# A two-layer graph network on one core: counts ten groups ahead, the last chunks held, the last group by tiles

**Profile.** The page is one execution under the profiler, slowest core; times in us unless marked ns, Lnnn a source line. Parts: engine busy times, 40 slices in busy tenths (PEclk is TensorE's granted clock), DMA queues, the critical chain, the costliest instruction groups (busy, mean ns, idle before and its releaser), DMA issues.

```text
span 584.5 us, 14427 instructions
## 1 busy us (share of the span) xinstructions
PE 492.3 (84%) x4288; PEld 395.4 (68%) x4288; DVE 407.1 (70%) x1712; ACT 327.8 (56%) x814; POOL 409.6 (70%) x423
## 2 busy tenths in 40 slices
PE   1299999998998888787877998898998988988991
PEld 0167677776776676566755876685777876867891
DVE  4697767768778867577776677767667777676353
ACT  1276666647656656455655565555555656564325
POOL 6777777777777777777777777777777777776000
PEclk9999999999567885598987888986987997899996
DMA  7623332333323332232333333232332333332003
GB/s 240 160 76 93 77 87 77 87 79 87 93 75 84 82 87 70 78 92 70 88 82 84 81 86 79 76 86 72 79 90 74 85 81 79 86 79 60 1 20 93
DMA packets 74337, 49.05 MB, mean 84 GB/s; under 512 B 53464, under 2 KB 67214, under 8 KB 74126
## 3 DMA queue, kind: packets, MB, share of 16 engines
q0 software_dynamic: 13312, 27.29, 16.6%
q1 hardware_dynamic: 60941, 20.77, 14.4%
HBM read 36.18 MB, written 1.60 MB: 65 GB/s over the span
## 4 chain that ended last, share of the span: by engine, by line
POOL 46%; PE 23%; issue 17%; DVE 8%; DMA 2%; ACT 1%; SPq 1%; DVEq 0%; ACTq 0%
POOL work L776 43%; PE ps L832 6%; PE ps L810 6%; PE ps L847 4%; POOL AT L776 3%; DVE work L909 2%; PE ps L567 1%; DMA work<-in_x,idx 1%; PE ps L822 1%; PE ps L636 1%; PE ps L587 1%; DMA bases<-in_first 1%; DVE work L941 1%; DVE work L899 1%; ACT work L1125 1%
## 5 line engine op out<-in xcount | busy, mean ns | idle before, releaser
L776 POOL DMA_INDIRECT work<-in_x,idx x336 | 329.7, 981 | 103.6 <-issue 101.5
L965 ACT CAST AT<-ps 128x350 f32 x416 | 197.0, 474 | 101.2 <-PE ps L850 63.6
L847 PE MATMUL ps<-work 128*128 128x350 f16 x416 | 141.2, 381 | 18.8 <-ACT AT L965 10.8
L909 DVE TENSOR_SCALAR work<-work 128x350 f16<-128x350 f16 x416 | 109.4, 319 | 22.4 <-PE ps L847 22.0
L832 PE MATMUL ps<-work 128*128 128x39 f32 x672 | 111.3, 323 | 7.2 <-issue 7.1
L832 PEld LDWEIGHTS ps<-work 128*128 128x128 f32 x672 | 104.0, 236 | 16.8 <-issue 11.2
L810 PE MATMUL ps<-AT 128*128 128x128 bf16 (+1 forms) x1575 | 111.5, 232 | 0.0
L941 DVE TENSOR_TENSOR work<-ps,work 128x512 f32<-128x512 f32 x84 | 57.9, 689 | 72.4 <-DMA work<-in_x,idx 72.1
L810 PEld LDWEIGHTS ps<-AT 128*128 128x128 f16 (+1 forms) x1575 | 103.2, 106 | 0.5
L847 PEld LDWEIGHTS ps<-work 128*128 128x128 f16 x416 | 55.9, 134 | 60.9 <-ACT AT L965 33.5
L776 POOL DMA_INDIRECT AT<-in_x,idx x80 | 78.9, 986 | 24.4 <-issue 23.8
(11 more groups left out here) (118 smaller groups left out, 463.8 us busy)
## 6 DMA issues: line engine op xcount, KB each, us to landing
work<-work SPq DMA_DIRECT2D x312, 32.0 KB
work<-in_x,idx POOLq DMA_INDIRECT x336
work<-in_efT SPq DMA_DIRECT2D x52, 64.0 KB
hT<-in_xT SPq DMA_DIRECT2D x1, 1600.0 KB, 11.3
xb<-in_x SPq DMA_DIRECT2D x25, 64.0 KB, 2.3
out<-work SPq DMA_DIRECT2D x6, 256.0 KB
AT<-in_x,idx POOLq DMA_INDIRECT x80
AT<-in_rows SPq DMA_DIRECT2D x1, 512.0 KB, 4.0
```

What stands on the lines that cost most here:

```text
L776: pool.indirect_dma_start(gathered_tile(u, j), None, x, bass.IndirectOffsetOnAxis(idx[:, t:t + 1], 0))\
L847: nc.tensor.matmul(psA[j % 2], own[j], mv[:, j, :], start=True, stop=False, skip_group_check=True).then_inc(mv_used, 1)
L909: nc.vector.tensor_scalar(mv[:, j, :], iota[:, 0:CCOLS], m_key[:, t:t + 1], None, ALU.is_equal).then_inc(mv_done, 1)
L965: nc.scalar.copy(AT[:, :, bass.ds(base[j], CWIN)], psA[j % 2].rearrange("p (a w) -> p a w", w=CWIN)).then_inc(copied, 1)
```

**Old kernel.**

| | us |
|---|---|
| median of three runs (lowest, highest) | 589.29 (587.49, 589.77) |
| the profiled execution's own time | 586.26 |
| its span | 584.5 |
| TensorE matmuls busy | 492.3 (84%) |
| VectorE busy | 407.1 (70%) |
| ScalarE busy | 327.8 (56%) |
| GpSimd busy | 409.6 (70%) |
| mean granted TensorE clock | 0.869 |

**Reference program.**

```
x, src, dst, edge_attr_16        # 3125 nodes x 128, 53125 edges sorted by dst, 16 features an edge
e      = (edge_attr @ We1 + be1) @ We2 + be2
msg    = relu(e + x[src])
pooled = segment_sum(msg, dst)
h      = (1 + eps) * x + pooled
h      = bn(relu(bn(h @ Wm1 + bm1)) @ Wm2 + bm2)
x1     = layernorm(x + h)
out1   = x1 @ W1 + b1
aggr   = segment_sum(x1[src], dst)
out    = layernorm(x1 + out1 + aggr @ W2 + b2)
```

**Modification.** Counts run ahead of the messages: every eighth slot from the 13th group on, ten times, counts two groups, so that the counts are complete ten groups before the end. A slot's room for products follows from how many groups it counts (42, 36 or 24 matmuls for none, one or two). A session may start with 8 pairs and with destinations whose own rows come up to four slots later; its eviction waits for them. The pairs of chunks 5 and 6 are kept out of the sessions and, once all counts are there, are summed in banks that stay open to the end. The last group's rows are added, passed through relu and multiplied tile by tile. The node steps take their bias product first, and the last two blocks' steps and the order of the chunks are written out by hand. The buffer mv of the one-hots is doubled, and the memory for GpSimd's DMA descriptors is set to 8192 bytes a partition. RING_END, up to which eight groups are gathered ahead, now follows the slot in which a group is counted.

```
-LEAST = 12
+LEAST = 8
+LATER = 4
+ROOM = [FILL + 6, FILL, FILL - 12]
+EXTRA_FROM, EXTRA_EACH, EXTRAS = 12, 8, 10
+def counted_in():
+    found, at = [], 0
+    for u in range(GROUPS):
+        n = 2 if u >= EXTRA_FROM and (u - EXTRA_FROM) % EXTRA_EACH == 0 and u < EXTRA_FROM + EXTRAS * EXTRA_EACH else 1
+        found.append(list(range(at, min(at + n, GROUPS))))
+        at = min(at + n, GROUPS)
+    return found
+COUNTED = counted_in()
+COUNT_SLOT = {v: u for u, vs in enumerate(COUNTED) for v in vs}
+HOLD_FROM = COUNT_SLOT[GROUPS - 1] + 1
+HELD = (5, 6)
 def plan():
...
-        room = FILL
-        while room >= PARTS:
+        room = ROOM[len(COUNTED[u])]
+        held = sorted(((d, b) for d, b in left if d // ZONES in HELD and u >= HOLD_FROM
+                       and NODE_SLOT[b] + READY <= u), key=lambda p: p[::-1])[:room // PARTS]
+        fill[u] += [(None, pair) for pair in held]
+        left -= set(held)
+        room -= PARTS * len(held)
+        while room >= PARTS and u < GROUPS - 1:
...
-                there = {c: sorted((d, b) for d, b in left if d in zones(c)
-                                   and max(NODE_SLOT[d], NODE_SLOT[b]) + READY <= u) for c in range(CHUNKS)}
+                there = {c: sorted((d, b) for d, b in left if d in zones(c) and c not in HELD
+                                   and NODE_SLOT[b] + READY <= u and NODE_SLOT[d] + READY <= u + 1 + LATER
+                                   and COUNT_SLOT[last_group(d)] < u) for c in range(CHUNKS)}
...
-RING_END = (FAR - 2) // RING * RING
+RING_END = (COUNT_SLOT[FAR] - 2) // RING * RING
...
-        mv = edge.take(GROUP * CCOLS // 2, F16).rearrange("p (j c) -> p j c", j=GROUP)
+        mv = edge.take(GROUP * CCOLS, F16).rearrange("p (g j c) -> p g j c", g=2, j=GROUP)
...
         def node_y(pe, q, parts=True):
...
+            nc.tensor.matmul(psY[:, 0:D], brow[:, 3, :], brow[:, 0, :], start=True, stop=False)
+            pe.wait_ge(r_done, q + 1)
             for h in range(HALVES):
-                nc.tensor.matmul(psY[:, 0:D], rT[:, h, :], wm2[:, h, :], start=(h == 0), stop=False)
-            nc.tensor.matmul(psY[:, 0:D], brow[:, 2, :], brow[:, 0, :], start=False, stop=True).then_inc(y_done, 1)
+                mm = nc.tensor.matmul(psY[:, 0:D], rT[:, h, :], wm2[:, h, :], start=False, stop=(h == HALVES - 1))
+            mm.then_inc(y_done, 1)
...
     edges_pe:
-                counts(u, (0, 1))
+                for v in COUNTED[u][:1]:
+                    counts(v, (0, 1))
                 if u:
                     sums(u - 1)
-                counts(u, (2, 3))
+                for v in COUNTED[u][:1]:
+                    counts(v, (2, 3))
                 node_pe_counts(pe, u)
+                for v in COUNTED[u][1:]:
+                    counts(v, (0, 1))
+                    counts(v, (2, 3))
...
     edges_dve, the last group:
+                    for j in range(GROUP):
+                        dve.wait_ge(end_rows[j], 16)
+                        nc.vector.tensor_tensor(gathered_tile(u, j), psE[:, j * D:(j + 1) * D], gathered_tile(u, j),
+                                                ALU.add).then_inc(end_sum, 1)
...
+        ORDER = [5, 0, 1, 2, 3, 4, 6]
+        HELD_EARLY = (5, 0, 1, 6)
         def late_pe(pe):
...
+            pe.wait_ge(lo_done, LAST - 1)
+            node_y(pe, LAST - 1)
+            pe.wait_ge(added, GROUPS)
+            pe.wait_ge(copied, TILES)
+            node_z(pe, LAST)
+            some(3, LAST - 1)
+            node_y(pe, LAST)
+            some(1, LAST - 1)
+            node_turn(pe, LAST - 1)
+            some(2, LAST - 1)
+            node_out1(pe, LAST - 1)
+            some(3, LAST - 1)
+            node_turn(pe, LAST)
+            some(2, LAST - 1)
+            node_out1(pe, LAST)
+            some(5, LAST)
             pe.wait_ge(lo_done, BLOCKS)
+            for c in ORDER:
+                add_pairs(pe, rest_of[c] + [(d, LAST) for d in zones(c)]).then_inc(acc_done, 1)
...
-    nc = bacc.Bacc("TRN2", target_bir_lowering=False, num_devices=1)
+    nc = bacc.Bacc("TRN2", target_bir_lowering=False, num_devices=1, dynamic_dma_scratch_size=8192)
```

More of the change, by code:

```diff
@@ L92, in plan @@
     for u in range(GROUPS):
-        room = FILL
-        while room >= PARTS:
+        room = ROOM[len(COUNTED[u])]
[5 more added lines that the diff above has]
+        while room >= PARTS and u < GROUPS - 1:
             if not todo:
-                if len(sums) >= 2 and u < sums[-2].end_slot + 2:
-                    break
-                there = {c: sorted((d, b) for d, b in left if d in zones(c)
-                                   and max(NODE_SLOT[d], NODE_SLOT[b]) + READY <= u) for c in range(CHUNKS)}
+                there = {c: sorted((d, b) for d, b in left if d in zones(c) and c not in HELD
+                                   and NODE_SLOT[b] + READY <= u and NODE_SLOT[d] + READY <= u + 1 + LATER
+                                   and COUNT_SLOT[last_group(d)] < u) for c in range(CHUNKS)}
                 c = max(there, key=lambda c: len(there[c]))
-                if len(there[c]) < LEAST:
+                if len(there[c]) < LEAST or len(sums) >= 2 and u < sums[-2].evict_slot + 1:
                     break
@@ L111, in plan @@
     if todo:
-        now.end(now.pairs[:-len(todo)], GROUPS - 1)
+        now.end(now.pairs[:-len(todo)], GROUPS - 2)
     return sums, fill, left | set(todo)
@@ L118 @@
 for s in SUMS:
-    EVICT.setdefault(min(s.end_slot + 1, GROUPS), []).append(s)
+    EVICT.setdefault(s.evict_slot, []).append(s)
 OWN = 4
@@ L356, in gnn_kernel @@
         sum_done = sem("sum_done")
+        end_rows = [sem(f"end_rows{j}") for j in range(GROUP)]
+        end_sum = sem("end_sum")
+        end_msg = sem("end_msg")
         msg_done = sem("msg_done")
@@ L407, in gnn_kernel @@
         psG = [bank(4), bank(5)]
-        ACC_BANK = [4, 5, 6, 7, 2, 0, 1]
+        ACC_BANK = [4, 5, 6, 7, 0, 2, 3]
         psV = bank(7)
@@ L635, in node_out1 @@
                     pe.wait_ge(rest_done, q)
-            nc.tensor.matmul(psY[:, D:3 * D], x1T[:, :], w12T, start=True, stop=False)
-            nc.tensor.matmul(psY[:, D:2 * D], brow[:, 2, :], brow[:, 1, :], start=False, stop=True).then_inc(o1_done, 1)
+            pe.wait_ge(y_sb, q + 1)
+            nc.tensor.matmul(psY[:, D:3 * D], brow[:, 3, :], brow[:, 1:3, :].rearrange("p k d -> p (k d)"), start=True, stop=False)
+            pe.wait_ge(x1T_done, q + 1)
+            nc.tensor.matmul(psY[:, D:3 * D], x1T[:, :], w12T, start=False, stop=True).then_inc(o1_done, 1)
         def node_res(dve, q):
@@ L775, in gather @@
                 t = u * GROUP + j
-                pool.indirect_dma_start(gathered_tile(u, j), None, x, bass.IndirectOffsetOnAxis(idx[:, t:t + 1], 0))\
-                    .then_inc(gathered[u % RING], 16)
+                n = min(P, EDGES - t * P)
+                pool.indirect_dma_start(gathered_tile(u, j)[0:n, :], None, x,
+                                        bass.IndirectOffsetOnAxis(idx[0:n, t:t + 1], 0))\
+                    .then_inc(gathered[u % RING] if u < GROUPS - 1 else end_rows[j], 16)
         def edges_sp(sp):
@@ L812, in products, with acc, free, add_pairs @@
             return mm
+        def acc(c):
+            return bank(ACC_BANK[c])
+        LAST = BLOCKS - 1
+        opened = set()
+        def free(pe, c):
+            if c < 2:
+                pe.wait_ge(evicted[c], sum(s.bank == c for s in SUMS))
+            elif c == 2:
+                pe.wait_ge(x1T_done, BLOCKS - 1)
+            elif c == 3:
+                pe.wait_ge(res_done, BLOCKS - 1)
+                pe.wait_ge(rest_done, BLOCKS - 1)
+            elif c == 4:
+                pe.wait_ge(x1T_done, BLOCKS)
+            else:
+                pe.wait_ge(copied, TILES)
+        def add_pairs(pe, pairs):
+            for d, b in pairs:
+                c = d // ZONES
+                if c not in opened:
+                    free(pe, c)
+                mm = products(acc(c), d, b, c not in opened, (d, b) == (zones(c)[-1], LAST))
+                opened.add(c)
+            return mm
         def edges_pe(pe):
@@ L829, in sums @@
                     pe.wait_ge(added, v)
-                pe.wait_ge(msg_done, v + 1)
+                if v < GROUPS - 1:
+                    pe.wait_ge(msg_done, v + 1)
                 for j in range(GROUP):
+                    if v == GROUPS - 1:
+                        pe.wait_ge(end_msg, j + 1)
                     mm = nc.tensor.matmul(psP, gathered_tile(v, j), od[:, v % 2, j, :],
@@ L855, in fill @@
                 for s, (d, b) in FILLERS[u]:
+                    if s is None:
+                        pe.wait_ge(lo_done, b + 1)
+                        add_pairs(pe, [(d, b)])
+                        continue
                     if (d, b) == s.pairs[0]:
@@ L906, in one_hots @@
                     t = v * GROUP + j
-                    if v:
-                        dve.wait_ge(mv_used, t - GROUP + 1)
```

(156 more changed lines are left out.)

34 lines of the change are left out of this document (20 added, 14 removed).

**After the run.** The edit cost 0.86% of the run time.

The changed kernel takes 594.0 us (median of 15 runs, 589.11 to 599.5) against 588.16 us (584.7 to 589.77) of the kernel before beside it: a ratio of 1.0086, 95% interval 1.0055 to 1.0117. It is slower by about 0.9%. Ratios here are of the fast runs alone (the run of 599.5 us was a slow one) and are not the quotients of the medians. The profiled execution took 589.11 us, span 587.3 us, mean granted clock 0.817 (before: 0.869). It is the fastest of the 15, so what its profile shows is less than the difference of the medians, 5.8 us.

A forecast was written before the change was run, and what follows sets the result against it. The prediction took GpSimd's gathers to bound the kernel over most of its span; -7 (pairs moved) -2 (last group) -1 (node steps) -1 (held chunk) +2 (added counts) = -9 us, 589.3 to 580.3 us, range 572 to 589.

The forecast's parts named there:

- GpSimd's gathers bound the edge stage, 535 us: Over most of the span: 416 gathers of about 0.98 us, each with 0.3 us of issue, make 535 us.
- A second group costs TensorE 2.4 us of matmuls less 0.7 us of products, mostly absorbed: 2 us in all: Ten slots counting two groups: spare time of about 0.5 us per group absorbs most within eight groups; 2 us charged.
- At the low clock some of it reaches GpSimd: Edge stage where TensorE's granted clock is 0.50: some extra counting cost reaches GpSimd; included in the 2 us charged.
- About 40 of some 127 pairs leave the tail: 7 us: Tail on TensorE: pairs of the last two chunks move under the gathers, 120 matmuls of 0.058 us, 7 us saved.
- The last group by tiles and without fill: 2 us: End of the edge stage: no fill before the last group's sums brings its last addition forward by about 2 us.
- Node steps 1 us: Tail: the reordered node steps save perhaps 1 us.
- the held chunk first 1 us: After TensorE, 14 us remain; the held chunk leaving first takes out one chunk's 2.2 us, of which 1 is counted.
- The sum -9 us: Whole kernel: -7 -2 -1 -1 +2 = -9 us, from 589.3 to 580.3 us.
- The way to the other side: No TensorE spare time at clock 0.50, or descriptor memory holds GpSimd: 17 us against 11 saved, 595 us; slower 0.11.
- The other half of that way, the smaller descriptor memory: Edge stage: the smaller descriptor memory holds GpSimd, so the ten extra counts come through whole, 595 us; slower 0.11.

**Why the prediction was wrong.**

Forecast were 580.3 us, 9 us less than the kernel before; measured were 594.0 us against 588.16.

The main cause: in slots that count two groups, TensorE must wait for ScalarE; in eight of the ten it stood idle for 1.8 to 3.1 us there. The second group's counts need PSUM banks whose copies ScalarE makes only behind the relu, and the relu waits for VectorE's sum. A slot lasts 9.0 us on average instead of 5.9, TensorE falls behind, and GpSimd, with buffers for four groups, is held for 13 us. With nothing changed but that ScalarE copies tiles 2 and 3 ahead of the relu in those slots, the kernel took 584.53 us, 1.0015 (0.9988 to 1.0042) of the kernel before, where the changed kernel measured 1.0086 (1.0055 to 1.0117) on one chip and 1.0187 (1.0135 to 1.0240) on another. The two orders did not run on the same chip, but the intervals do not touch. What stays open: with this order the slots still lasted 7.8 us, and the time only came back to that of the kernel before, although its tail, from the last gather's start to the end of the profile, was 43.4 us against the 47.2 of the kernel before on the first chip.

- *GpSimd's gathers bound the edge stage, 535 us.* Right for before (416 times 0.98 and 0.3 us is 532 us, and the last gather started at 537.35); in the changed kernel they still take 0.98 us each, but the last one starts 7.1 us late, as TensorE's sums free the buffers late. In the chain that ended last GpSimd's share fell from 46% to 1%, and TensorE's rose from 23% to 56% (16% and 43% in a profile of the changed kernel on another chip).
- *A second group costs TensorE 2.4 us of matmuls less 0.7 us of products, mostly absorbed: 2 us in all.* This step failed. The price was read as TensorE's busy time alone. A slot with two groups grew by 3.1 us on average over the same slots before, to as much as 11.2 us, and most of that was not work: with the second group's matmuls and one-hots cut to a few columns the slot still lasted 8.3 us and the kernel was at 1.0139 (1.0105 to 1.0172). The dependency was not followed: eight tiles pass through two PSUM banks, each copied in 0.46 to 0.51 us, in the order in which ScalarE has them. What reached the last gather was 7.1 us, where 2 had been charged. The buffers of eight groups that end one ring earlier show no cost: up to 417 us no wait of GpSimd for sums was longer than 0.31 us.
- *At the low clock some of it reaches GpSimd.* The direction was right, but the clock was taken as given. The gap itself is followed by the low clock: behind each of the eight gaps the 350-column matmul takes 0.45 us, the level of 1.2 GHz, and ahead of six of them it took 0.32, the level of 2.4 GHz (ahead of the other two the clock was already low). Around the longest, 3.10 us up to 123.04 us, the granted clock was 1.00 from 117.0 to 119.9 us and 0.50 from 123.0 to 127.0. The Trainium skill, TensorE: Matmul & The Clock Gate, "A second HAM failure mode: psum-queue depth-cycling", tells of another kernel in which cycling through PSUM banks left TensorE short idle spells between groups of matmuls, with the clock going back and forth between its two levels. The trace here agrees, with these gaps and these two levels. With 40 idle-filling matmuls in each gap, GpSimd's waits fell from 13.0 to 4.8 us and the kernel took 587.83 us, 1.0060 (1.0022 to 1.0099). How much of the loss is the gap and how much the clock behind it is not settled: with the second group's counts moved behind the products the gaps were shorter, the mean clock stayed at 0.807 and the ratio was 1.0098; with no counts ahead at all the mean clock was as low, 0.805, and the ratio 1.0019.
- *About 40 of some 127 pairs leave the tail: 7 us.* Mis-sized, and misread: 137 pairs, 411 matmuls, were left for the tail before (127 and 381 had been read). The changed plan leaves 107, so 30 were moved. Of those 90 matmuls 54 came out of the pieces between the last nodes' steps (102 by the program before, 48 after). The last piece shrank by 36: from when the last node's rows are ready to TensorE's end it is 15.7 us instead of 18.0, 2.3 us gained.
- *The last group by tiles and without fill: 2 us.* It did not come: the last sums start 8.1 us behind the last gather, before 6.1. Its size was right where TensorE is not behind: with the counts ahead undone and the rest kept, they start 4.1 us behind it, 2.0 us sooner. In the changed kernel TensorE is behind there; the slots ahead of it carry 42 products each, but no run takes those apart from the rest.
- *Node steps 1 us, the held chunk first 1 us.* Right in sign, larger: 2.1 us from the last sums to the last rows (8.7 against 10.8), 1.8 us from TensorE's end to the end (10.4 against 12.2; the 14 us that had been read as following TensorE start at the fifth chunk's row, ahead of TensorE's end).
- The sum -9 us was, in the profiles, -4.3 in the tail and +7.1 ahead of the last gather, 2.8 us in all; the medians differ by 5.8 us, and the other 3 us no profile shows. The way to the other side that was named, TensorE without spare time at the low clock and all ten counts coming through as work, 595 us, is the nearest to what happened. That the measured 594.0 lies so near is luck: it was reckoned as 17 us lost against 11 saved, and the loss came mostly from waiting. The other half of that way, the smaller descriptor memory, shows no cost in any run.

With the counts ahead, the held chunks and the new sessions all undone, and the new tail kept, the kernel took 583.76 us, 1.0019 (0.9993 to 1.0046): the rest of the change costs nothing that shows.

**What to carry to other kernels.**

When work is doubled up in a slot of a pipeline, don't price it by the busy time of the engine that seems full: follow one item through every engine and every buffer in the order of their programs, here count, PSUM bank, copy, and what the copying engine does ahead of it. Here an average spare time of 0.5 us a slot did not absorb slots that grew by 3.1 us, with buffers for four groups behind them. Where an engine waits for several semaphores, read the rows of all the engines around the gap: the releaser that the profile names (VectorE here) was not the one whose order made it.

**What the runs showed of the hardware.**

TensorE's granted clock fell behind rather short gaps: in the changed kernel, after idle times of 2.1 to 3.1 us, the 350-column matmul took 0.45 us where it had taken 0.32 just ahead of them, and with the second group's counts moved behind the products the same happened after 1.0 to 1.2 us. It does not always fall at once: after gaps of 1.50 us (ScalarE's copies moved ahead) and 1.54 us (one-hots cut) the first such matmul still took 0.32 and 0.31 us, and the next 0.47.

Like stretches met different clocks: from 76 to 126 us TensorE was busy for 41.13 us in the changed kernel with a clock of 0.63, and for 47.83 us before with 1.00. Busy time alone does not tell which: without counts ahead it was busy for 46.83 us there, and the clock was 0.59. With 400 matmuls added for nothing the mean clock was 0.858 to 0.883 over its ten runs, against 0.808 to 0.854 over the fifteen of the changed kernel. Nor does the mean clock tell the time: without counts ahead it was 0.793 to 0.837 in ten runs, against 0.812 to 0.866 of the kernel before beside it, at a ratio of 1.0019.

The changed kernel also spread more from run to run (589.1 to 599.5 us) than the kernel before (584.7 to 589.8 us).
